# Vision block on 8 cores: the down product of two tiles is summed in the residual's PSUM bank, with new bank lists and engine orders

## The edit

Five things are changed. Tiles 0 and 1 have their down products added by TensorE onto the residual in the "em" bank (`start=False`), and ScalarE copies the sum to `res`; their `keep_residual` and their VectorE `result` are gone, tile 2 keeps both. Two banks now hold nothing but the residuals of tiles 0 and 1, so that five are left for the other jobs. The block scales of units 1, 2, 6, 11 and 13 pass to GpSimd, and those of 4, 12 and 15 to VectorE. Some rounding, back and dequantizing steps change between VectorE and GpSimd. The orders of the DMA, GpSimd, ScalarE, VectorE and TensorE programs are new.

```diff
-SCALED_BY_POOL = (0, 4, 8, 12, 15, 16)
+SCALED_BY_POOL = (0, 1, 2, 6, 8, 11, 13, 16)

 BANK_JOBS = {
-    0: [("wt", 0, 1), ("v", 1), ("wt", 3, 0), ("gu", 0, 2), ("gu", 1, 2), ("ht", 1, 0), ("ht", 1, 1)],
-    1: [("em", 2), ("ht", 0, 0)],
-    2: [("r", 0), ("zt", 1), ("wt", 1, 0), ("r", 1), ("wt", 2, 0), ("wt", 3, 1), ("gu", 0, 1), ("dt", 1), ("dn", 0), ("ht", 2, 0)],
-    3: [("zt", 0), ("k", 0), ("zt", 2), ("wt", 1, 1), ("wt", 2, 1), ("gu", 0, 0), ("xt", 2), ("ht", 0, 1), ("ht", 2, 1)],
-    5: [("wt", 0, 0), ("v", 0), ("k", 1), ("xt", 1), ("gu", 1, 1), ("dt", 0), ("ht", 0, 2), ("ht", 1, 2), ("dn", 2)],
-    6: [("em", 0), ("xt", 0), ("gu", 1, 0), ("gu", 2, 0), ("dn", 1)],
-    7: [("em", 1), ("gu", 2, 1), ("dt", 2)],
+    0: [("k", 0), ("zt", 1), ("v", 1), ("xt", 0), ("gu", 0, 0), ("gu", 1, 1), ("gu", 2, 1), ("ht", 0, 0), ("ht", 1, 0)],
+    1: [("em", 2), ("xt", 2), ("ht", 0, 2), ("ht", 2, 1)],
+    2: [("em", 0)],
+    3: [("em", 1)],
+    5: [("zt", 0), ("r", 0), ("zt", 2), ("wt", 1, 0), ("wt", 1, 1), ("r", 1), ("wt", 2, 1), ("wt", 3, 0), ("xt", 1), ("gu", 1, 0), ("dt", 1), ("dt", 2)],
+    6: [("wt", 0, 1), ("v", 0), ("k", 1), ("wt", 2, 0), ("wt", 3, 1), ("gu", 0, 1), ("dt", 0), ("ht", 0, 1), ("ht", 1, 2), ("dn", 2)],
+    7: [("wt", 0, 0), ("gu", 0, 2), ("gu", 1, 2), ("gu", 2, 0), ("ht", 1, 1), ("ht", 2, 0)],
 }
...
# DMA queue
             load_part(1)
+            load_patches(0)
+            load_positions()
             load_part(2)
-            load_positions()
             load_embed(0)
-            load_patches(0)
...
# GpSimd
             block_scale_p(0)
-            round_by_m(0)
+            block_scale_p(1)
             back_by_m(0)
+            block_scale_p(2)
             dequant(1)
-            dequant(0)
...
             ln3_small(0)
-            block_scale_p(4)
             back_by_m(3)
+            block_scale_p(6)
             dequant(3)
             round_by_m(6)
-            back_by_m(6)
             dequant(6)
...
             round_by_m(10)
+            dequant(9)
             back_by_m(10)
-            dequant(9)
-            dequant(10)
             round_by_m(13)
             dequant(12)
             block_scale_p(16)
-            block_scale_p(15)
+            back_by_m(13)
             dequant(13)
-            dequant(15)
             round_by_m(16)
-            back_by_m(16)
+            dequant(16)
...
# ScalarE
+            def out_copy(j):
+                n = COUNT[j]
+                bank, used = bank_of("em", j)
+                act.wait_ge(s_sum[j], 1)
+                nc.scalar.activation(res[0:n, j, :], banks[bank][0:n, 0:C], ACT.Copy).then_inc(free[bank], 1)
...
             x_norm(0)
             receptance(1)
             magnitude(6)
-            silu_table()
-            keep_residual(0)
-            magnitude(4)
+            residual(2)
             weights_full(2, 1)
             weights_full(2, 0)
+            magnitude(4)
+            silu_table()
             x_out(0)
+            weights_full(3, 0)
+            x_norm(1)
             weights_full(3, 1)
-            x_norm(1)
-            weights_full(3, 0)
...
             h_out(2, 0)
+            out_copy(0)
             h_out(2, 1)
+            out_copy(1)
             store_second_half()
...
# VectorE
             magic(0)
+            round_by_m(0)
             block_inverse(1)
             scaled(1)
+            dequant(0)
...
             magic(6)
-            block_inverse(4)
             scaled(4)
+            back_by_m(6)
...
             block_inverse(14)
-            back_by_m(13)
             scaled(14)
+            block_scale(15)
             block_inverse(15)
-            block_inverse(16)
-            scaled(15)
             round_fused(14)
-            scaled(16)
+            scaled(15)
             back_fused(14)
-            round_fused(15)
+            block_inverse(16)
             dequant(14)
+            round_fused(15)
+            scaled(16)
             back_fused(15)
-            result(0)
             magic(16)
-            dequant(16)
-            result(1)
+            dequant(15)
+            back_by_m(16)
             result(2)
...
# TensorE, down(j, p)
-                bank, used = bank_of("dn", j)
-                ps, done = take("dn", j) if p == 0 else (banks[bank], full[bank])
+                if j < LAST:
+                    ps, done = banks[bank_of("em", j)[0]], s_sum[j]
+                elif p == 0:
+                    ps, done = take("dn", j)
+                else:
+                    bank, used = bank_of("dn", j)
+                    ps, done = banks[bank], full[bank]
...
-                                                start=begin, stop=end)
+                                                start=False, stop=end, skip_group_check=True)
...
# TensorE, order
             embed(0)
+            turn_weights(0)
             embed(1)
-            turn_weights(0)
...
+            mix_out(0)
             turn_weights(1)
-            mix_out(0)
...
             gate_up(0, 0)
+            gate_up(0, 2)
             gate_up(0, 1)
-            gate_up(0, 2)
...
+            turn_down(0)
             turn_down(1)
-            turn_down(0)
             gate_up_last(2, 1)
             gate_up_last(2, 0)
             turn_h(0, 0)
+            turn_down(2)
             turn_h(0, 2)
             turn_h(0, 1)
-            turn_down(2)
```

More of the change, by code:

```diff
@@ L182, in build @@
         rkv_flat = [sb(f"rkv{g}", [P, KC * WIDTH[g] + ROWS[LAST] - HALF]) for g in range(len(GROUPS))]
-        h2 = sb("h2", [P, TILES, C])
+        h2 = sb("h2", [P, P])
         stats3 = sb("stats3", [P, TILES, 6])
@@ L249, in build @@
         s_silu = [sem(f"silu_ready{i}") for i in range(len(H_UNITS))]
+        s_sum = [sem(f"down_added{j}") for j in range(LAST)]
         s_out = sem("result_stored")
@@ L286, in store @@
             def store(j):
-                bank, used = bank_of("dn", j)
+                bank, used = bank_of("dn" if j == LAST else "em", j)
                 sp.wait_ge(free[bank], used + 1)
@@ L424, in _ @@
             ln3_small(2)
+            dequant(5)
             block_scale_p(8)
+            block_scale_p(11)
             dequant(4)
-            dequant(5)
             round_by_m(8)
@@ L431, in _ @@
             round_by_m(9)
-            block_scale_p(12)
+            block_scale_p(13)
             back_by_m(9)
             round_by_m(10)
+            dequant(9)
             back_by_m(10)
-            dequant(9)
-            dequant(10)
             round_by_m(13)
@@ L530, in keep_residual @@
                 act.wait_ge(s_u2[j], 1)
[L531 to L535, removed]
+                nc.scalar.activation(h2[0:n, 0:P], banks[bank][0:n, 0:P], ACT.Copy)
+                nc.scalar.activation(h2[n:2 * n, 0:P], banks[bank][0:n, P:C], ACT.Copy).then_inc(free[bank], 1)
+            def out_copy(j):
[3 more added lines that the diff above has]
+                nc.scalar.activation(res[0:n, j, :], banks[bank][0:n, 0:C], ACT.Copy).then_inc(free[bank], 1)
             def magnitude(u):
@@ L600, in _ @@
             magnitude(2)
+            weights_full(0, 0)
             norm(0)
-            residual(0)
+            weights_full(0, 1)
             affine(0)
-            weights_full(0, 0)
             own_part(0, 0)
@@ L609, in _ @@
             norm(1)
+            residual(0)
             receptance(0)
             norm(2)
-            weights_full(0, 1)
             affine(1)
@@ L616, in _ @@
             weights_full(1, 0)
-            residual(2)
             own_part(1, 1)
             own_part(1, 2)
+            weights_full(1, 1)
             residual(1)
-            weights_full(1, 1)
             x_norm(0)
@@ L624, in _ @@
             magnitude(6)
-            silu_table()
-            keep_residual(0)
-            magnitude(4)
+            residual(2)
             weights_full(2, 1)
             weights_full(2, 0)
+            magnitude(4)
+            silu_table()
             x_out(0)
+            weights_full(3, 0)
+            x_norm(1)
             weights_full(3, 1)
-            x_norm(1)
-            weights_full(3, 0)
             magnitude(5)
+            gate(0, 0)
             magnitude(7)
+            gate(0, 2)
+            x_out(1)
             x_norm(2)
             gate(0, 1)
[L638 to L642, removed]
             magnitude(8)
@@ L646, in _ @@
             gate(1, 1)
+            keep_residual(2)
+            magnitude(10)
             magnitude(11)
-            magnitude(10)
             x_out(2)
@@ L651, in _ @@
             gate(2, 1)
+            down_out(1)
+            magnitude(12)
+            magnitude(13)
             down_out(0)
-            magnitude(12)
-            down_out(1)
-            magnitude(13)
             h_out(0, 0)
@@ L663, in _ @@
             magnitude(15)
+            h_out(1, 1)
             magnitude(16)
-            h_out(1, 1)
             h_out(1, 2)
             h_out(2, 0)
+            out_copy(0)
             h_out(2, 1)
```

(94 more changed lines are left out.)

## What the kernel has to compute

```python
h = tok(x)                       # 16x16 patches (768) @ W.T + b, cls token, + pos_enc
h = h + attn(layernorm(h))       # attn(x) = x + Wo(sigmoid(R) * (S*first + K) * V), S a scan of K with decay
                                 # K, V, R from token-shift mixes of layernorm(x)*ln_w + ln_b
h = h + ffn(layernorm(h))

def fp4_quant_dequant(x):        # blocks of 16 along the last dim
    scale = max(max(abs(xb)) / 6, 1e-12)
    return GRID[searchsorted(MID, abs(xb / scale))] * sign(xb) * scale
def fp4_linear(x, w): return fp4_quant_dequant(x) @ fp4_quant_dequant(w).T
def ffn(x):                      # 256 -> 704 -> 256
    g, y = fp4_linear(x, w_gate), fp4_linear(x, w_up)
    return fp4_linear(silu(g) * y, w_down)
```

## Baseline

| what | value |
|---|---|
| time, median of 3 | 64.99 us |
| the profiled execution: its time; span of the slowest core | 64.96 us; 63.1 us |
| spans of the 8 cores | 61.9 to 63.1 us |
| TensorE (PE) matmul busy | 54.3 us, 86% |
| VectorE (DVE) busy | 50.3 us, 80% |
| GpSimd (POOL) busy | 39.5 us, 63% |
| ScalarE (ACT) busy | 36.7 us, 58% |
| chain that ended last, shares | DVE 44%, PE 16%, ACT 10%, DMA 9%, POOL 8%, issue 7% |

### Its profile

The page is one execution under the profiler, slowest core; times in us unless marked ns, Lnnn a source line. Parts: engine busy times, 40 slices in busy tenths (PEclk is TensorE's granted clock), DMA queues, the critical chain, the costliest instruction groups (busy, mean ns, idle before and its releaser), DMA issues.

```text
span 63.1 us, 1047 instructions; the slowest of 8 cores (61.9 to 63.1 us)
## 1 busy us (share of the span) xinstructions
PE 54.3 (86%) x292; PEld 38.6 (61%) x292; DVE 50.3 (80%) x151; ACT 36.7 (58%) x90; POOL 39.5 (63%) x79
## 2 busy tenths in 40 slices
PE   0799949899989995989969799979999999999910
PEld 0799938668866793768765533434467278766800
DVE  0046699985999999999999999999999999894210
ACT  0745935014069989999089886793472956643100
POOL 5602068096699589838989998139989949516000
PEclk9999999999999999999999999999999999999999
DMA  0796999999983000000000000000000000002021
GB/s 0 167 197 171 329 253 260 319 333 366 320 302 145 7 10 5 5 5 0 0 0 0 0 0 0 0 0 0 0 0 0 10 0 0 0 0 72 5 74 42
DMA packets 2277, 5.36 MB, mean 85 GB/s; under 512 B 424, under 2 KB 992, under 8 KB 2144
## 3 DMA queue, kind: packets, MB, share of 16 engines
q1 hardware_dynamic: 2048, 5.26, 28.8%
q10 hardware_dynamic: 224, 0.04, 0.4%
HBM read 5.00 MB, written 0.30 MB: 84 GB/s over the span
## 4 chain that ended last, share of the span: by engine, by line
DVE 44%; PE 16%; ACT 10%; DMA 9%; POOL 8%; issue 7%; SPq 1%; DVEq 0%; ACTq 0%
DMA gu_nat<-in_w_gate_up 9%; DVE bank L686 5%; PE bank L1023 4%; DVE bank L696 4%; ACT q_abs L541 3%; DVE gu_nat L702 3%; PE bank L1044 3%; DVE q_abs L710 3%; DVE mixed L769 3%; DVE hid L702 3%; PE bank L1145 3%; DVE hid L832 3%; PE bank L1149 2%; DVE q_scale L336 2%; ACT xt L490 2%
## 5 line engine op out<-in xcount | busy, mean ns | idle before, releaser
L1088 PE MATMUL bank<-gu_full,x_full 128*111 128x512 f32 (+3 forms) x24 | 10.1, 563 | 0.5 <-ACT x_full L550 0.5
L997 PE MATMUL bank<-ident 128*128 128x128 f32 x42 | 7.2, 348 | 2.0 <-POOL cst L351 2.0
L1023 PE MATMUL bank<-w_t,patch_t 128*111 128x256 f32 (+2 forms) x36 | 8.4, 384 | 0.3 <-DMA patch_t<-in_patches 0.3
L997 PEld LDWEIGHTS bank<-ident 128*128 128x128 f32 x42 | 7.0, 261 | 2.1 <-POOL cst L351 2.0
L1088 PEld LDWEIGHTS bank<-gu_full,x_full 128*111 128x111 f32 (+1 forms) x24 | 4.1, 180 | 5.6 <-issue 4.3
L1044 PE MATMUL bank<-mixed,att_t 128*128 128x111 f32 (+1 forms) x48 | 7.2, 303 | 0.2 <-issue 0.2
L1044 PEld LDWEIGHTS bank<-mixed,att_t 128*128 128x128 f32 x48 | 6.6, 190 | 1.2 <-issue 1.1
L1023 PEld LDWEIGHTS bank<-w_t,patch_t 128*111 128x111 f32 (+2 forms) x36 | 5.8, 166 | 2.4 <-DMA patch_t<-in_patches 0.5
L329 POOL TENSOR_TENSOR gu_nat<-gu_nat,q_scale 128x768 f32<-128x768 f32 (+1 forms) x4 | 5.5, 1384 | 2.0 <-DVE gu_nat L729 1.9
L541 ACT ACTIVATE q_abs<-gu_nat 128x768 bf16<-128x768 f32 (+1 forms) x4 | 3.2, 789 | 5.5 <-DVE gu_nat L702 5.5
L1145 PE MATMUL bank<-dn_t,h_dqt 128*111 128x256 f32 (+3 forms) x24 | 6.1, 383 | 0.0
(11 more groups left out here) (106 smaller groups left out, 126.7 us busy)
## 6 DMA issues: line engine op xcount, KB each, us to landing
gu_nat<-in_w_gate_up SPq DMA_DIRECT2D x3, 384.0 KB, 6.4
att_t<-in_w_mix SPq DMA_DIRECT2D x1, 1024.0 KB, 13.3
w_t<-in_w_embed SPq DMA_DIRECT2D x2, 384.0 KB, 8.6
dn_nat<-in_w_down SPq DMA_DIRECT2D x1, 704.0 KB, 14.4
patch_t<-in_patches SPq DMA_DIRECT2D x1, 363.0 KB, 10.1
patch_t<-in_patches SPq DMA_DIRECT2D x1, 333.0 KB, 8.7
gu_nat<-in_w_gate_up SPq DMA_DIRECT2D x1, 256.0 KB, 3.2
patch_t<-in_patches SPq DMA_DIRECT2D x1, 192.0 KB, 10.5
```

The lines of the kernel that those rows point to most:

```text
L997: nc.tensor.matmul(banks[bank][:, 0:P], ident[:, :], ident[:, :], start=True, stop=True)
L1023: last = nc.tensor.matmul(ps[0:n, 0:C], patch_t[:, at:at + n], w_t[:, c, :], start=False, stop=(c == FC - 1))
L1088: last = nc.tensor.matmul(both(ps[0:n, 0:2 * cn]), x_full[:, j, k, 0:n], both(gu_full[:, k, :])[:, :, c0:c0 + cn], start=(k == 0), stop=(k ...
```

## On the chip

The kernel now needs 2.5% more time.

The kernel after takes 66.56 us, the median of 4 runs (66.45 to 66.78), against 64.98 us before. The ratio is 1.0253, with a 95% interval of 1.0217 to 1.0288: 1.6 us slower. The profiled execution took 66.78 us. The spans of its eight cores are 64.2, 64.0, 63.0, 64.2, 63.8, 64.5, 62.7 and 64.6 us. Two cores, 2 and 6, are shorter than the other six by 1.4 us in the mean. Executions in which some cores showed a lower granted clock and took longer are left out of every time and ratio that follows.

The account below looks back on a forecast made before the run. The prediction took TensorE as the bound from 42.1 us, with the start of tile 0's gate and up products deciding. It summed 65.0 + 0.2 + 0.05 - 0.15 = 65.1 us, range 64.4 to 65.9 us.

Parts of the forecast that it names:

- the likelier side: Whole kernel: slower, at a chance of 0.42, against 0.36 for faster and 0.22 for within 0.3%.
- the sum itself: Whole kernel: 65.0 + 0.2 + 0.05 - 0.15 = 65.1 us.
- the x path: Ahead of tile 0's gate and up products: input through unit 6 and the copy of x, some 0.2 us later on TensorE.
- the table load: ScalarE's 1.28 us load for SiLU, now right ahead of the copy of x, estimated at 36.1 us instead of 35.70.
- the last copies: At the end, ScalarE copies tile 1's sum at about 59.45 us, where VectorE had finished it at 59.01.
- the banks: Five banks bring more waits on VectorE's frees; no separate size given.
- The new DMA order and the early orders of VectorE: New instruction orders in the DMA and VectorE programs may give 0.1 to 0.3 us back.
- TensorE bounds the kernel from 42 us on: From 42.1 us to the last product TensorE is busy 17.93 of 18.00 us and can't use VectorE's savings.
- The copy of x 0.4 us later from the table load: Ahead of tile 0's gate and up products: copy at 36.1 us, not 35.70; some 0.2 us left on TensorE.
- the back step that goes to VectorE: On the way to the copy of x: 0.68 us on GpSimd becomes about 0.42, gaining 0.26 if VectorE is free.
- The late copies and stores at the end: At the end, the store of tile 1's sum moves close to the last one, costing 0 to 0.1 us.
- the sums on the residual: Taking 0.42 us additions off VectorE and two residual copies off ScalarE buys next to nothing by itself.

## Review

### Why the prediction was wrong

The main cause of the slowdown is a collision between VectorE and GpSimd over SBUF that the change sets up at about 28.5 us. The change moves one small block scale (unit 4 of the quantizing jobs, 0.40 us) from GpSimd to VectorE. GpSimd's next step, a subtraction over 128 x 768 elements of 1.65 us, then starts 0.09 us after the start of VectorE's last mixing step, and no longer after its end. Both read two operands from SBUF. On six of eight cores VectorE lost, and a step of 0.4 us took 1.95 us. From the first of the last four mixing steps to the first gate and up product it was 10.2 us on those six cores and 8.7 us on the two others, so 1.47 of the 1.54 us went into the start of these products and stayed to the end. Three measurements show it. With a wait that lets GpSimd start only after the mixing step, and all else of the change kept, the kernel took 65.30 us (65.20 us in a second set). With only that block scale put back it took 65.42 us. With only that block scale moved in the old kernel it took 66.57 us from 65.04 us, as much as the whole change.

- **The time, 65.1 us with a range of 64.4 to 65.9 us, against 66.56 us measured.** The direction was that of the likelier side; the size was not. The step that failed is the sum itself: it took every instruction's duration as given by the trace before, wherever the change would move it. It had terms for the x path, the table load, the last copies and the banks, and none for two engines that meet in SBUF. That term measured 1.3 us in the time (66.56 to 65.30) and 1.54 us on the cores that lose.
- **The new DMA order and the early orders of VectorE as a gain of 0.1 to 0.3 us.** That gain came: the last four mixing steps began at 26.9 to 27.1 us in the mean of the eight cores in five traced kernels with the new orders, and at 27.3 and 27.4 us in the two with the old. Which of the orders brought it was not tried. What failed is that the prediction looked at what leaves an engine and not at what then starts sooner. GpSimd lost 0.40 us of work in front of its back step. GpSimd's back step had time to spare there (made to wait 0.33 us for the mixing step, it held nothing back that shows), and without the 0.40 us the distance was gone that kept the two instructions apart.
- **TensorE bounds the kernel from 42 us on, and the start of the gate and up products decides.** The second half held. With the collision the first of these products started at 37.72 us on the slowest core, against 36.26 us before, and of the 1.6 us at the end 1.46 us are there. The first half, that nothing VectorE does there could matter, was too strong: from the first gate and up product to the last products it was 22.49 us on that core (37.72 to 60.21), where it had been 22.36 us (36.26 to 58.62), and in it TensorE waited 0.32 us for a piece of the hidden layer from VectorE, where the trace before has no such wait.
- **The copy of x 0.4 us later from the table load, with 0.26 us gained from the back step that goes to VectorE.** The mechanisms were there; the gain was sized too large and the loss too small. With GpSimd made to wait, so that nothing collides, the turn of x by TensorE began 7.14 us after the first of the last four mixing steps on the slowest core, against 7.22 us before: 0.1 us gained. From the turn to ScalarE's copy of x, with the table load between them, it was 1.09 us against 0.58: 0.5 us lost. The earlier start of the mixing, 27.00 us against 27.34 in the mean of the cores, made this good, and the copy of x started at 35.71 us against 35.70 on the slowest cores, where the forecast put it 0.4 us later. With the table load moved back to its old place, behind the residual of tile 2, the copy of x came 0.45 us earlier, and the kernel was slower still (67.42 us), since VectorE then waited for another product of ScalarE.
- **The late copies and stores at the end, 0 to 0.1 us.** Right: from the start of the last products to the end of the span it was 4.4 us after and 4.5 us before.
- **The change's own subject, the sums on the residual, buys next to nothing.** Roughly right, and worth some 0.3 to 0.4 us: with GpSimd's wait kept and those down products summed afresh in the bank, with VectorE adding the residual as before, the kernel took 65.56 us against 65.20 us. Part of that is a bank that ScalarE freed 0.25 us too late for TensorE.

What stays open are the last 0.3 us: with GpSimd's wait the kernel is still at a ratio of 1.0051 (1.0020 to 1.0081), and 1.0049 in the second set. Its gate and up products start at 35.71 us in the mean of the eight cores, as before. From there to the last products it takes 22.54 us on the slowest core, 0.2 us more than before. Its trace has one wait there that the trace before has not, right ahead of the first down product:

```profile
51.69 0.41 PE L1122 MATMUL bank<-ident,hid 111*128 111x111 f32 x2 [0.33 <-DVE hid L330]
```

Whether this wait is the loss, and whether it comes from the five banks or from the new orders, was not tried.

The sign was in the trace before the change. There GpSimd's 0.72 us step and a two-operand step of VectorE meet in the hidden layer (core 4):

```profile
47.20 0.35 DVE L723 SCALAR_TENSOR_TENSOR hid<-q_abs,hid 111x192 f32<-111x192 bf16 x1
...
47.48 0.72 POOL L323 TENSOR_TENSOR hid<-q_abs,hid 111x256 f32<-111x256 bf16 x1
47.60 0.82 DVE L729 SCALAR_TENSOR_TENSOR hid<-q_abs,hid 111x192 f32<-111x192 bf16 x1
```

The same shape takes 0.35 us in the row ahead and 0.82 us when GpSimd's step has started 0.12 us earlier; it ends 0.22 us after GpSimd's. One such pair of rows, found by asking why one of a group is twice as long as its neighbours, would have put the collision among the ways in which the change turns out slower.

### What to carry to other kernels

When work moves between VectorE and GpSimd, look at what the engine that loses work starts next, and beside which instruction of the other engine that will fall. If both read two tensors from SBUF, add the longer one's duration as a possible cost, and if the shorter one is on the path, order them with a wait: here 0.33 us of waiting on GpSimd saved 1.3 us. On several cores the time is that of the unluckiest one, so a collision that is lost on half of the cores is paid in full; compare the same line across all cores to find it.

### What the runs showed of the hardware

- In this kernel VectorE's mixing step, with two inputs in SBUF, and GpSimd's back step, which reads SBUF, held one another. Where VectorE lost, its step took 1.54 us more and ended 0.2 us after GpSimd's (six cores); where GpSimd lost, its step took 0.17 us more (1.82 against 1.65 us, two cores). The Trainium skill states on its page "SBUF — State Buffer", section "Who interferes with whom", that such a pair contends. The Trainium skill adds on the same page, section "Summary: rules for kernel authors", that the second one to issue fully blocks until the first finishes. The traces agree that one of the two is held, and that VectorE, where it lost, was held until GpSimd's step was nearly or wholly done.
- By the recorded starts VectorE was first each time, by 0.09 us, and still it lost on six of eight cores, on seven in the kernel with the table load moved, and on four in the old kernel with the one scale moved. By the Trainium skill, page "SBUF — State Buffer", section "Who interferes with whom", the order of issue decides who blocks. Starts in the trace that lie this close do not tell who that is, and the outcome differs from core to core. It seems to differ from one execution to the next as well: core 5 had spans of 64.5, 63.1, 62.1 and 62.6 us in the four executions of the kernel after, of which only the first was traced.
- VectorE's scan, with one input in SBUF and one in PSUM, was not held. In the kernel in which GpSimd waits for the mixing step, the scan of 128 x 370 elements ran from 29.09 us beside GpSimd's same step (28.91 to 30.57 us) and took 0.86 us; in the kernel after, where it ran when GpSimd's step had ended, it took 0.86 us too.
